# Rebuilding the first stages of an eight-core transformer layer: where the weight means are taken, how the projection weights are rounded, and the shape of the attention loop

### What is the reference?

```python
x = x + attn_block(layernorm(x)); x = x + ffn_block(layernorm(x))

def attn_block(x):                      # H = 2048, 16 heads of 128, 8 blocks per sequence
    h = rmsnorm(x, attn_norm_w)
    q, k, v = bitlinear(h, qkv_w)       # 2048 -> 3 * 2048
    q, k = rope(q), rope(k)
    ctx = block_causal_attention(q, k, v)   # inside blocks of 256 tokens
    x1 = x + bitlinear(ctx, o_w)
    gate, val = rmsnorm(x1, ffn_norm_w) @ ffn_up_w.T
    return x1 + bitlinear(silu(gate) * val, ffn_down_w)

def bitlinear(x, w):                    # int8-like activations, ternary weights
    xs = 127 / max(max|x| per token, 1e-5);  xq = clip(round(x * xs), -128, 127) / xs
    ws = 1 / max(mean|w|, 1e-5);             wq = clip(round(w * ws), -1, 1) / ws
    return xq @ wq.T                    # mean|w| is over the whole matrix
```

### Which lines change?

Only the mean of the qkv weight is taken ahead of the projections, in the same stage as the norm of the tokens: 40 of its 48 tiles go through four buffers, the last 8 stay in SBUF as the first 8 weight tiles. The token tiles and the stored norm move to the GpSimd queue. The mean of the output weight is summed by ScalarE during the projections, that of the down weight during the attention (8 tiles) and the up projection (24 tiles). A mean is spread over the partitions by one matmul with a matrix of ones.

In the projections a weight tile of 128x2048 is rounded by two ScalarE instructions (scale and add a large constant, subtract it) and clipped by one on VectorE, into one of two buffers of a whole block; the first two tiles are still done by VectorE alone. The rotation uses two products over all 512 columns and two sums; the sine table holds both signs and both tables are scaled once. TensorE turns tile i-1 after the matmuls of tile i, and ScalarE copies it out. v stays in SBUF; ScalarE scales it out of PSUM.

The attention works on 16 units of 4 heads each. The mask is added by matmuls with the identity; one VectorE reduction takes all maxima of a unit; the scores of unit u+1 are issued before the values of unit u, with two sets of PSUM banks, and the context of a block is rounded and turned during the next block's units. The fences between means and norm, and between norm and projections, are gone. The stages behind are the same but for the down weight's sums.

The diff, cut to its core (the code that goes away is in the functions above; arena offsets, inputs from the host and fence numbers are left out):

```diff
         return V(10 * KB + int(off_kb * KB), rows, cols, dtype)
...
+    WSPEC = (("qkv", D, QKV_N, 0, 48), ("o", D, D, 48, 64), ("dn", INTER, D, 64, 96))
...
+    mring = [PV(96 + 8 * i, 128, 2048, F32) for i in range(4)]
+    wfix = [PV(32 + 8 * i, 128, 2048, F32) for i in range(8)]
+    sink_s = PV(128, 128, 2048, BF16)
...
+    dring = [PV(128 + 8 * i, 128, 2048, F32) for i in range(4)]
...
+    vS = PV(96, 128, 8 * D, BF16).rearrange("p (t f) -> p t f", t=8)
+    qring = [PV(128 + 8 * i, 128, 2048, F32) for i in range(3)]
+    wq2 = [PV(152 + 16 * i, 128, 8192, BF16) for i in range(2)]
...
+    ropeA, ropeB = PV(188, 128, 512, F32), PV(190, 128, 512, F32)
+    ropeQ = [PV(192 + i, 128, 512, BF16) for i in range(2)]
...
-            e.dma_start(out=wfs[i % 2][:, 0:2048], in_=src).then_inc(S("mean_ld%d" % (i % 2)), 16)
+        for i in range(48):
+            if i < 40:
+                if i >= 4:
+                    e.wait_ge(S("mean_abs"), i - 3)
+                e.dma_start(out=mring[i % 4], in_=wq_u[8 + i]).then_inc(S("mean_ld%d" % (i % 4)), 16)
+            else:
+                e.dma_start(out=wfix[i - 40], in_=wq_u[i - 40]).then_inc(S("wfix_ld%d" % (i - 40)), 16)
...
+        e.wait_ge(S("tr_cp"), 16)
+        e.wait_ge(S("mean_abs"), 48)
+        e.wait_ge(S("y_st0"), 16 * NTC // 2)
+        e.wait_ge(S("y_st1"), 16 * NTC // 2)
+        for n in range(8, 48):
+            m = n - 8
+            if m >= 3:
+                e.wait_ge(S("qk_a"), n - 4)
+            e.dma_start(out=qring[m % 3], in_=wq_u[n]).then_inc(S("qw_ld%d" % (m % 3)), 16)
...
+        fence_wait(e, 4)
+        for n in range(24):
+            if n >= 4:
+                e.wait_ge(S("mean_abs"), 72 + n - 3)
+            e.dma_start(out=dring[n % 4], in_=wdn_u[8 + n]).then_inc(S("dm_ld%d" % (n % 4)), 16)
...
     def gpsimd(e):
-        fence_wait(e, 6)
+        e.dma_start(out=anw_s, in_=anw_in).then_inc(S("anw_ld"), 16)
+        for tc in range(NTC + 2):
+            b = tc % 2
+            if tc >= 2:
+                e.wait_ge(S("y_done"), tc - 1)
+                e.dma_start(out=y_hbm[(tc - 2) * 128:(tc - 1) * 128, :], in_=y_s[b]).then_inc(S("y_st%d" % b), 16)
+            if tc < NTC:
+                e.dma_start(out=x_s[b], in_=x_in[tc * 128:(tc + 1) * 128, :]).then_inc(S("x_ld%d" % b), 16)
...
+        def mean_total(i, bank):
             e.wait_ge(S("csum"), i + 1)
-            if i:
...
+
+        e.wait_ge(S("tr_cp"), 16)
+        for i in range(96):
+            w, tc = i // NTC, i % NTC
...
+        def at_scores(u):
+            b, g = u // 4, u % 4
+            t0, t1 = 2 * b, 2 * b + 1
+            if u >= 2:
+                e.wait_ge(S("at_ev"), 2 * (u - 1))
+                n = ctx_turned(u - 2)
+                if n is not None:
+                    e.wait_ge(S("ctx_cp"), 2 * (n + 1))
+            sb = 3 * (u % 2)
+            e.matmul(pm[sb][:], identb, mask0.unsqueeze(1).broadcast_to([128, 4, 128]), start=True, stop=False)
+            for h in range(4):
+                mm = e.matmul(pm[sb][:, h * 128:(h + 1) * 128], qT[:, 4 * g + h, t0, :], kT[:, 4 * g + h, t0, :],
+                              start=False, stop=h == 3)
+            for p in range(2):
+                e.matmul(pm[sb + 1 + p][:], identb, mask1.unsqueeze(1).broadcast_to([128, 2, 256]),
+                         start=True, stop=False)
+                for hh in range(2):
+                    h = 4 * g + 2 * p + hh
+                    mm = e.matmul(pm[sb + 1 + p][:, hh * 256:(hh + 1) * 256], qT[:, h, t1, :],
+                                  kT[:, h, t0:t0 + 2, :].rearrange("p t c -> p (t c)"), start=False, stop=hh == 1)
+            mm.then_inc(S("at_s"), 1)
...
+        def at_values(u):
+            b, g = u // 4, u % 4
+            sb = 3 * (u % 2)
+            P, PT = Pb[u % 2], PTb[u % 2]
+            t_p0, t_p1 = pm[sb].bitcast(BF16), pm[sb + 1].bitcast(BF16)
+            e.wait_ge(S("at_exp"), 8 * u + 4)
+            for h in range(4):
+                tr = e.transpose(t_p0[:, h * 128:(h + 1) * 128], P[:, h * 128:(h + 1) * 128], identb)
+            tr.then_inc(S("at_tr"), 1)
+            e.wait_ge(S("at_exp"), 8 * u + 8)
+            for h in range(8):
+                tr = e.transpose(t_p1[:, h * 128:(h + 1) * 128], P[:, 512 + h * 128:512 + (h + 1) * 128], identb)
+            tr.then_inc(S("at_tr"), 1)
+            c0, c1 = pm[sb + 2], pm[6 + u % 2]
+            e.wait_ge(S("at_cp"), 2 * u + 1)
+            for h in range(4):
+                vh = slice((4 * g + h) * 128, (4 * g + h + 1) * 128)
+                mm = e.matmul(c0[:, h * 128:(h + 1) * 128], PT[:, h * 128:(h + 1) * 128], vS[:, 2 * b, vh],
+                              start=True, stop=True)
+            mm.then_inc(S("at_pv"), 1)
+            e.wait_ge(S("at_cp"), 2 * u + 2)
+            for h in range(4):
+                vh = slice((4 * g + h) * 128, (4 * g + h + 1) * 128)
+                for i in range(2):
+                    o = 512 + (2 * h + i) * 128
+                    mm = e.matmul(c1[:, h * 128:(h + 1) * 128], PT[:, o:o + 128], vS[:, 2 * b + i, vh],
+                                  start=i == 0, stop=i == 1)
+            mm.then_inc(S("at_pv"), 1)
...
+                at_scores(u + 1)
+            at_values(u)
+            if ctx_turned(u) is not None:
+                turn_ctx(ctx_turned(u), u)
+        e.wait_ge(S("at_ev"), 32)
+        for t in (6, 7):
+            turn_ctx(t, t)
+        e.drain().then_inc(S("end_pe"), 1)
+
         fence_wait(e, 2)
...
+        def mean_unit(i, src, sink):
             if i:
                 e.wait_ge(S("mean_abs"), i)
-            e.activation(out=sinkb, in_=wfs[b][:, 0:2048], func=AF.Abs, accum_out=msum[:, i:i + 1]).then_inc(
...
+        def round_unit(n):
+            w, c = n // 4, n % 4
+            if n < 8:
+                src = wfix[n]
+            else:
+                m = n - 8
+                src = qring[m % 3]
+                e.wait_ge(S("qw_ld%d" % (m % 3)), 16 * (m // 3 + 1))
+                e.wait_ge(S("qk_mm"), 8 * (w - 1))
+            A(e.activation(out=src, in_=src, func=AF.Identity, scale=sw["qkv"], bias=cMAG))
+            A.wait()
+            e.activation(out=wq2[w % 2][:, c * 2048:(c + 1) * 2048], in_=src, func=AF.Identity,
+                         bias=cNMAG).then_inc(S("qk_a"), 1)
+
+        e.wait_ge(S("sw"), 1)
+        e.wait_ge(S("y_st0"), 16 * NTC // 2)
...
+        for i in range(97):
+            w, tc = i // NTC, i % NTC
+            if 1 <= i <= 64:
+                j = i - 1
+                e.wait_ge(S("tr"), TR_QK + i)
+                h0 = (j // NTC % 4) * 4
+                e.activation(out=(qT if j < 32 else kT)[:, h0:h0 + 4, j % NTC, :],
+                             in_=ptb[j % 2][:, 0:512].rearrange("p (h c) -> p h c", h=4), func=AF.Copy).then_inc(
+                                 S("tr_cp"), 1)
+            elif i > 64:
+                j = i - 1
+                e.wait_ge(S("qk_mm"), i)
+                cb = (j // NTC - 8) * 512
+                e.activation(out=vS[:, j % NTC, cb:cb + 512], in_=pm[j % 4][:], func=AF.Copy,
+                             scale=a_q[:, j % NTC:j % NTC + 1]).then_inc(S("v_ev"), 1)
+            if w < 11 and tc in (0, 1, 3, 4):
+                round_unit(4 * (w + 1) + (0, 1, 3, 4).index(tc))
+            if w < 8 and tc >= 6:
+                n = 2 * w + tc - 6
+                e.wait_ge(S("om_ld%d" % (n % 4)), 16 * (n // 4 + 1))
+                mean_unit(48 + n, mring[n % 4], qscr)
         e.drain().then_inc(S("end_act"), 1)
 
-        A = Chain(e, S("a_step"))
-        e.wait_ge(S("ones"), 3)
-        for tc in range(NTC):
-            s1, ssq, m_, var_, al, nb, r2_, tmp, m1_, mh, c_ = lnc[tc]
...
+        def at_exp(u):
+            sb = 3 * (u % 2)
+            P = Pb[u % 2]
+            e.wait_ge(S("at_bias"), u + 1)
+            if u >= 2:
+                e.wait_ge(S("at_tr"), 2 * (u - 1))
+            bi, rs = biasc[u % 2], rsumc[u % 2]
+            for h in range(4):
+                e.activation(out=P[:, h * 128:(h + 1) * 128], in_=pm[sb][:, h * 128:(h + 1) * 128], func=AF.Exp,
+                             bias=bi[:, h:h + 1], scale=RSC, accum_out=rs[:, h:h + 1]).then_inc(S("at_exp"), 1)
+            for h in range(4):
+                e.activation(out=P[:, 512 + h * 256:512 + (h + 1) * 256],
+                             in_=pm[sb + 1 + h // 2][:, (h % 2) * 256:(h % 2 + 1) * 256], func=AF.Exp,
+                             bias=bi[:, 4 + h:5 + h], scale=RSC, accum_out=rs[:, 4 + h:5 + h]).then_inc(S("at_exp"), 1)
...
+        def ctx_round(t):
+            e.wait_ge(S("ctx_i"), t + 1)
+            if t >= 2:
+                e.wait_ge(S("ctx_tr"), 2 * (t - 1))
+            e.activation(out=ctxq_b[t % 2], in_=ctx_f[t % 4], func=AF.Identity, bias=cNMAG).then_inc(S("ctx_b"), 1)
...
+        def mean_scale(i, bank):
+            name, rows, cols, _, _ = WSPEC[i]
             e.wait_ge(S("mean_mm"), i + 1)
```

(165 more changed lines are left out.)

446 lines of the change are left out of this document (152 added, 294 removed).

### Where does the old version spend its time?

How to read it: one execution, slowest core, us unless ns; L and a number is a source line. 1 busy time by engine, 2 the same in 40 slices (tenths; PEclk the granted TensorE clock), 3 DMA queues, 4 the chain that set the end, 5 groups by cost and what they waited for, 6 DMA issues and landing times.

```text
span 4581.5 us, 45301 instructions; the slowest of 8 cores (4552.6 to 4581.5 us)
## 1 busy us (share of the span) xinstructions
PE 2896.1 (63%) x15769; PEld 1425.1 (31%) x15769; DVE 2244.7 (49%) x3399; ACT 1283.7 (28%) x1321; POOL 75.9 (2%) x132
## 2 busy tenths in 40 slices
PE   0000035545455222263799929949999999999999
PEld 0000012212122111122344414425555555555554
DVE  0003754454533555546211177466666666665565
ACT  4543200000000111101111100036666666654443
POOL 0000000000000000000000000000000000000000
PEclk9999987878777555586899959969999999999999
DMA  7874222121121000135544416333333333344443
GB/s 249 270 257 174 84 83 72 37 74 37 37 92 65 10 10 10 46 117 177 106 78 75 72 38 211 135 131 134 134 138 135 133 138 137 131 151 164 163 166 119
DMA packets 115183, 525.97 MB, mean 115 GB/s; under 512 B 11920, under 2 KB 16400, under 8 KB 68624
## 3 DMA queue, kind: packets, MB, share of 16 engines
q1 hardware_dynamic: 98576, 464.35, 29.6%
q0 software_dynamic: 16384, 58.73, 6.1%
HBM read 518.85 MB, written 37.75 MB: 121 GB/s over the span
## 4 chain that ended last, share of the span: by engine, by line
PE 61%; DVE 20%; DMA 9%; ACT 4%; issue 4%; DVEq 1%; SPq 0%; ACTq 0%; POOLq 0%
PE pm L545 19%; PE pm L479 10%; PE pm L578 10%; PE pm L402 9%; DVE arena L768 8%; DVE arena L765 5%; PE pm L504 4%; DMA arena<-wqkvT 4%; PE pm L527 4%; DVE arena L764 3%; DMA arena<-wdn_u 3%; DVE arena L771 2%; PE pm L366 2%; ACT arena L592 2%; PE pm L457 2%
## 5 line engine op out<-in xcount | busy, mean ns | idle before, releaser
L768 DVE TENSOR_TENSOR arena<-arena 128x2048 bf16<-128x2048 bf16 (+6 forms) x912 | 1031.7, 1131 | 118.6 <-DVE arena L768 46.1
L545 PE MATMUL pm<-arena 128*128 128x512 bf16 x4096 | 906.8, 380 | 0.0
L366 PE MATMUL pm<-arena 128*128 128x128 bf16 x960 | 121.1, 287 | 798.8 <-ACT arena L630 221.1
L402 PE MATMUL pm<-arena 128*128 128x512 bf16 x1536 | 422.2, 441 | 223.8 <-DVE arena L768 223.8
L545 PEld LDWEIGHTS pm<-arena 128*128 128x128 bf16 x4096 | 395.9, 98 | 454.5 <-issue 2.5
L694 ACT ACTIVATE arena<-arena 128x2048 bf16<-128x2048 f32 x192 | 366.7, 1910 | 581.4 <-DVE arena L768 568.6
L578 PE MATMUL pm<-arena 128*128 128x512 bf16 x2048 | 452.5, 379 | 0.5 <-DVE arena L768 0.5
L479 PE MATMUL pm<-arena 128*128 128x512 bf16 x2048 | 444.1, 380 | 13.5 <-DMA arena<-wup_u 13.5
L768 DVE TENSOR_TENSOR arena<-arena,pm 128x512 f32<-128x512 f32 (+1 forms) x350 | 221.7, 682 | 375.5 <-PE pm L479 373.2
L697 ACT ACTIVATE arena<-arena 128x2048 bf16<-128x2048 f32 x192 | 366.7, 1910 | 57.1 <-PE pm L545 31.0
L366 PEld LDWEIGHTS pm<-arena 128*128 128x128 bf16 x960 | 85.2, 126 | 860.3 <-issue 858.8
(11 more groups left out here) (86 smaller groups left out, 1737.5 us busy)
## 6 DMA issues: line engine op xcount, KB each, us to landing
arena<-wgu_u SPq DMA_DIRECT2D x128, 1024.0 KB, 4.8
arena<-wdn_u SPq DMA_DIRECT2D x64, 1024.0 KB, 5.7
arena<-wpr_u SPq DMA_DIRECT2D x64, 1024.0 KB, 4.9
arena<-wqkvT SPq DMA_DIRECT2D x48, 1024.0 KB, 5.6
arena<-wqkvT SPq DMA_DIRECT2D x24, 2048.0 KB, 9.8
arena<-wup_u POOLq DMA_DIRECT2D x64, 512.0 KB, 5.1
arena<-woT SPq DMA_DIRECT2D x16, 1024.0 KB, 5.8
arena<-x SPq DMA_DIRECT2D x16, 1024.0 KB, 8.0
```

The source lines that it names most:

```text
L366: i = e.transpose(ptb[bank][:, j * 128:(j + 1) * 128], src[:, j * 128:(j + 1) * 128], identb)
L402: mm = e.matmul(pm[i % 4][:], actT[:, k, tc, :], wqh[k // 8][:, (k % 8) * 512:(k % 8 + 1) * 512], start=k == 0, stop=k == KD - 1)
L545: mm = e.matmul(pm[o % 5][:], kc(wqg[u % 3])[:, k, :], actT[:, k, th * 4:th * 4 + 4, :].rearrange("p t c -> p (t c)"), start=k == 0, stop= ...
L768: return e.tensor_tensor(out=out, in0=a, in1=b, op=op)
```

### How long did it take before?

| | us |
|---|---|
| time of the kernel, median of 3 runs | 4576.13 (4573.28 to 4664.83) |
| the profiled execution's own time | 4583.45 |
| span of its slowest core (core 5) | 4581.5 |
| weight means | 0 to about 390 |
| norm of the tokens | about 390 to 586 |
| q, k and v projections | about 586 to 1458 |
| attention | about 1458 to 1909 |
| output projection | 1909 to 2115 |
| norm, up projection and its rounding | 2115 to 2740 |
| the rest | 2740 to 4581 |

### What was predicted before the run?

Up to 1909 us no engine was taken as the limit for long: stages and engines take turns. Overlapped, 235 + 385 + 195 = 815 us replace 1909, giving 3482; with 25 us for queues, 3505 us was predicted, range 3410 to 3640.

### What happened to the run time?

The kernel takes 3432.0 us after the change (median of three executions, 3431.07 to 3433.69) against 4576.1 us before (4573.28 to 4580.27): a ratio of 0.75, 95% interval 0.7483 to 0.7517.

What follows compares the result with a forecast made beforehand.

Steps and rivals of the forecast that it cites:

- three overlaps: Stages up to 1909 us: start 235 us, projections 385 us and attention 195 us, 815 us in all in place of 1909.
- 25 us added for queues: Whole kernel: 25 us added to the summed 3482 us for queues that block each other.
- the down weight's sums: Up projection: these sums hide there, where ScalarE is busy 70 of 452 us.
- 10 for the first weights: Projections: 10 us for the first weights, on top of 375 us.
- 335 us of matmuls at the rate of the up projection: Projections: 1,536 matmuls need 335 us, from the up projection's 2,056 in 446 us at a clock of 0.99.
- 25 us for the turns: Projections: TensorE's turns take some 25 us beside the matmuls.
- 265 us at the old rate: Start: about 68 MB in one stage that hides the norm take 265 us at the old transfer rate, 257 GB/s.
- 207 us with the queues full: Start: the same about 68 MB take 207 us with the queues full; 235 us was taken.
- The cycle of a plain unit: Attention: a unit needs VectorE about 5.5 us, plus about 3 us waiting for scores and values; 136 us in all.
- the term for rounding and turning the contexts: Attention: the contexts' rounding raises 136 us to some 195 us.
- The other side: ScalarE's in-order passes stop the turns, engines go in lockstep, TensorE at half clock: about 4690 us; slower given 0.01.

### Why was the prediction right?

The kernel came out at 3432.0 us; 3505 us with a range of 3410 to 3640 had been forecast, by three overlaps with prices of 235 + 385 + 195 us in place of 1909, nothing changed behind them, and 25 us added for queues (the sum gives 3507). The three overlaps came as described, each a little cheaper than its price. One thing went the other way: the down weight's sums, which were to hide in the up projection, cost some 7 us there.

**The main cause: TensorE's work no longer takes turns with VectorE in the projections.** That is the largest part of the gain, 496 of 1151 us: from the first to the last projection matmul it took 845 us before and takes 349 us now. Before, TensorE stood still for VectorE for 404 of the 845 us, 199 us for rounded weights and 205 us for rotated tiles; now it is busy all but a fraction of a microsecond. Put back alone, the old way of rounding a block's weights only behind the matmuls of the block before cost 241 us, the turn of each tile right after its own matmuls 209 us, and the rounding by VectorE in place of ScalarE 74 us; the three together made the projections 743 us long, 394 us more than with the change. The prediction priced this at 375 us, plus 10 for the first weights: 335 us of matmuls at the rate of the up projection, 25 us for the turns, and 15 us that it didn't name. The matmuls came as priced. A turn lengthens a tile by 0.22 us, 14 us over 64 tiles and not 25, and the unnamed 15 us nearly vanished: neither VectorE (163 us busy of 349) nor ScalarE (259) held TensorE up after its first wait.

**The start.** 235 us had been forecast for sums and norm, and 10 more for the first weights; the first matmul stood at 235 us with both. The 235 was a choice between 265 us at the old rate and 207 us with the queues full. The reason given, that transfers bind it and the norm hides, is what the windows show: DMA share 0.95 at 306 GB/s, where two buffers had given 0.78 and 257 GB/s. With the sums of the other two weights put back at the start the kernel took 3583.5 us, 151 us more, for 48 MB more. Where those sums went instead they cost only the 7 us in front of the up projection. The rest of the start's gain, the norm under the transfers and the faster rate, was not undone in any run. The Trainium skill (DMA: Bandwidth & Descriptors, section "Specifications") gives about 358 GB/s as HBM's limit for one core; the trace's 306 GB/s with all eight cores reading lies below it, and whether HBM or the 16 engines end it no run here tells.

**The attention.** 195 us had been forecast, 163 came. The cycle of a plain unit was right (8.26 us against 8.5, with 2.97 us of VectorE's waiting for the next scores against 3); mis-sized was the term for rounding and turning the contexts, 59 us: 16 cycles of 8.26 are 132 us, so it measured 31 us. Six of the eight contexts share a unit with the look-ahead. Each gives VectorE about 6 us of work, half of it falls into that wait, and the unit takes 11.2 to 11.7 us, some 3 us longer; the last two contexts stand alone behind the last unit, for 14 us. Where the attention's 290 us come from was left open by the prediction. Without the look-ahead the kernel took 3497.7 us, 66 us more, so the look-ahead is the smaller part; by the traces the larger goes with VectorE's work, 230 us in 721 instructions before and 116 us in 208 now, and with the end of v's way through HBM. That part was read from the traces, not tested.

**What lies behind.** Nothing had been forecast; 11 us came on top in the slowest cores. From the first matmul of the output projection to the first of the up projection the median of the eight cores rose from 267.6 to 276.7 us, and with the other two weights' sums put back at the start it was 269.5 us. The first matmuls of the up projection wait 20.5 us for their weights, 13.5 us before and 13.2 us with the sums put back: the tiles for the down weight's sums, loaded at the same time, are the cause of about 7 of the 11 us. The rest is within the spread of the cores, 270 to 282 us for this stretch. Of the 25 us added for queues that block each other, these 7 us are what came.

**The other side.** Engines in lockstep at the half clock would have made about 4690 us. The run with three things undone is the nearest to it: 3843 us, at a mean clock of 0.84 in the projections, so even the old order inside the projections would have left the change far ahead.

Undoing has thus shown 151 us of the start, 394 us of the projections and 63 us of the attention, about 610 of the 1151 us; the rest is read from the traces.

### What carries over to other kernels?

Before making an instruction faster, ask which engine stands still while it runs: here the same matmuls, sums and rounding cost 743 or 349 us by their order and by which engine rounds. The two means that were worth most were a second buffer for a whole weight block (241 us) and letting the consumer of a slow step work one tile behind (209 us). A reduction over weights that is needed late can be summed in a later stage whose engine is idle; what counts is that nothing waits for it, and the sign of that is a stage whose length doesn't move. Its transfers count too: here they made the up projection's first weights some 7 us late. Such a small price is seen in the median of all cores, not in one slowest core against another.

### What did the runs show that was not expected?

- The granted clock was a second price on these waits. With 2.65 us of waiting per tile the projection matmuls took 365.5 us at a clock of 0.95, with gaps of 19 us between blocks 364.6 us at 0.82, with neither 344.9 us at 1.00. Behind a gap of 19.94 us 16 matmuls took 5.41 us, and the next 16 again the 3.62 us of the steady state. The Trainium skill (TensorE: Matmul & The Clock Gate, section "HAM oscillation — how this bites in real kernels") tells of a matmul kernel whose clock falls in each wait between its bursts, so that every burst starts slow; the trace agrees, with 20 us of the 233 us that the gaps cost the projections as the price here.
- Each transfer was slower and the whole faster: 1 MB landed in 5.6 us with two buffers and in 17 us with four and a second queue, while the rate rose from 257 to 306 GB/s. Which of the two, the buffers or the queue, raised it was not tested.
- ScalarE's pass over 128x2048 took 2.08 us with a scale and a bias from columns and 2.00 us with a bias alone, against 1.91 us for the sums without either (another function and other types too). 8 passes a block come to 16.3 us, not 15.3, and TensorE did not wait for them.
- Rounding on VectorE, two compares and a subtraction, costs 3.8 us a tile; two ScalarE passes and a clip cost 4.1 us and 0.69 us. The total is larger, but most of it is on the engine that has room.
